# Whole numbers in the quantised layer, its up product in the second pass, and constants prepared ahead of each stage

### What is the reference?

```python
def _L2_ffn_ref(x, w_gate, w_up, w_down):
    def act_qdq(x):                      # one scale for the whole tensor
        scale = jnp.maximum(jnp.max(jnp.abs(x)) / 32767.0, 1e-12)
        return jnp.clip(jnp.round(x / scale), -32768.0, 32767.0) * scale
    def fixed_qdq_u16(x):
        return jnp.clip(jnp.round(x * 65536.0), 0.0, 65535.0) / 65536.0
    x = act_qdq(x)
    up = act_qdq(x @ lpbq_dequant(w_up).T)       # 4-bit weights, a scale per 32
    gate = act_qdq(x @ lpbq_dequant(w_gate).T)
    sig = fixed_qdq_u16(jax.nn.sigmoid(gate))
    gate = act_qdq(gate * sig)
    o = act_qdq(gate * up)
    return o @ lpbq_dequant(w_down).T
```

### What was edited?

In the quantised layer, values stay whole numbers and the scales are multiplied into later constants. Pass A makes the gate product only; the up product for the maximum is made in pass B. ScalarE takes rounding steps over from VectorE, buffers go from two to three or four, and the hardware loops become unrolled passes in written orders. The maximum of the layer's input is taken sample by sample in the loop of `part_1b` (`f2.amax`). Constants are loaded and prepared earlier: the expert weights during `part_1a`, those of the loop of `part_1b` and the 4-bit weights beside the expert blocks (`prepare`), those of `part_3` beside pass A (`late`). The bias products at the start take bfloat16 thirds stacked on 96 rows in place of float32.

```diff
+ACT_2A = """
+    a.int
+"""
+DVE_2A = """
+    a.scale a.gate@2
+"""
+PE_2A = """
+    a.gate
+"""
+ACT_2B = """
+    b.sig@2 b.round b.tanh@1 b.int
+"""
+DVE_2B = """
+    b.gated@1 b.max@1 b.up b.clip
+"""
+PE_2B = """
+    b.gate b.up@1
+"""
+ACT_2C = """
+    c.up0 c.gated0 c.up1 c.int1 c.gated1
+"""
+DVE_2C = """
+    c.product1@1 c.max1@1 c.int0 c.product0 c.max0
+"""
+PE_2C = """
+    c.up0 c.up1
+"""
+ACT_2D = """
+    d.round
+"""
+DVE_2D = """
+    d.int d.add@1
+"""
+PE_2D = """
+    d.down
+"""
...
+    x1.stats@1 x2.score@5 f1.uq@4 x1.aggr@1 x1.rden@2 x2.x@6 x2.rden@5 f2.stats@6 f2.aggr@6 x1.x@2 x1.norm@1
+    f1.stats@2 f1.aggr@2 f2.norm@6 f1.x@4 x2.M@5 x2.stats@4 f1.norm@2 x2.aggr@4 f1.amax@2 f1.inv@2 f1.scale@2
+    x2.negM@5 f1.round@2 f1.xq@2 x2.norm@4 f1.silu@3 f1.uamax@3 f1.uclip@3 x1.max@1 x2.rsum@5 f1.urec@3 x2.hc@5
+    f1.uscale@3 x2.ehq@5 f2.amax@9 x1.z x2.max@4
...
+        shared["moe_loads"] = [
+            (shared["ln2_col"][:, 0:1], d["L0_ffn_ln2_w"]), (shared["ln2_col"][:, 1:2], d["L0_ffn_ln2_b"]), (shared["j_row"][:], d["block_row"]),
+            (w_gv.rearrange("p (e n) -> p e n", e=MOE0), d["L0_ffn_expert_wv"].rearrange("e c n -> c e n")),
+            (w_dn.rearrange("p (e k n) -> p e k n", e=MOE0, k=CHUNKS0), d["L0_ffn_expert_proj"].rearrange("e (k c) n -> c e k n", c=CH)),
+            (shared["w_up1"], d["L1_ffn_w1"]), (shared["w_dn1"], d["L1_ffn_w2"].rearrange("(k c) n -> c k n", c=CH)),
+        ]
...
+                if e == BATCH // 4:
+                    for dst, src in moe_loads:
+                        sp.dma_start(dst, src).then_inc(moe_in, 16)
...
+            pe.wait_ge(thirds_done, N_THIRDS)
+            for k in range(KEYS):
+                n, j = k // 32, k % 32
+                last = nc.tensor.matmul((xs, xp)[n // 2][:, n % 2, j * HEADS:(j + 1) * HEADS], bucket_bf[:, KEYS - 1 - k:KEYS - 1 - k + TOK],
+                                        emb_bf, start=True, stop=True)
...
+            then(nc.vector.tensor_copy(bucket_bf, bucket))
+            then(nc.vector.tensor_copy(emb_bf, emb))
+            for part in range(2):
+                for lower in range(part + 1, 3):
+                    at = slice(lower * BUCKETS, (lower + 1) * BUCKETS)
+                    then(nc.vector.tensor_tensor(emb[at, :], emb[at, :], emb_bf[at, :], ALU.subtract))
+                    then(nc.vector.tensor_copy(emb_bf[at, :], emb[at, :]))
...
+                if j == NB:
+                    sp.wait_ge(moe_in, 16 * len(moe_loads) + 64)
+                    for dst, src in weight_loads:
+                        sp.dma_start(dst, src).then_inc(weights_in, 16)
+                    for e in range(NC):
+                        load(e)
...
+                nc.vector.tensor_reduce(xmax[:, e:e + 1], xnT_all[:, e * TOK:(e + 1) * TOK], X_AXIS, ALU.max, apply_absolute_value=True).then_inc(dve_done, DVE_M.did("f2.amax", e))
...
+            def prepare():
...
+                blocks_in = w_rows.rearrange("p m (b i) -> p (m b) i", i=QBLOCK)
+                per_block = [128, 3 * FF2 // QBLOCK, QBLOCK]
+                then(nc.vector.tensor_reduce(w_s[:], blocks_in, X_AXIS, ALU.max, apply_absolute_value=True))
+                then(nc.vector.tensor_scalar(w_s[:], w_s[:], 1.0 / 7.0, 1e-12, ALU.mult, ALU.max))
+                then(nc.vector.reciprocal(w_inv[:], w_s[:]))
+                then(nc.vector.tensor_tensor(blocks_in, blocks_in, w_inv[:].unsqueeze(2).to_broadcast(per_block), ALU.mult))
+                then(nc.vector.tensor_scalar(blocks_in, blocks_in, ROUND, None, ALU.add))
+                then(nc.vector.scalar_tensor_tensor(blocks_in, blocks_in, ROUND, w_s[:].unsqueeze(2).to_broadcast(per_block), ALU.subtract, ALU.mult))
+                assert steps == SETUP_C
+            preparation = prepare()
+            def beside(name, j):
+                if name == "b.act" and j >= 2 * NB:
+                    next(preparation, None)
...
+            go_through(DVE_L, dict(b=blocks), beside)
...
+        late_loads = [
+            (before, d["before"]), (L["w_txt"][:], d["L3_xattn_Ws"]), (L["w_feat"][:], d["L3_xattn_W"]), (L["w_gate"][:, 0:1], d["L3_xattn_Wcw"]), (L["w_gate"][:, 1:2], d["L3_xattn_Wcb"]),
+            (L["b_gate"][:, 0:1], d["L3_xattn_bcw"].to_broadcast([128, 1])), (L["b_gate"][:, 1:2], d["L3_xattn_bcb"].to_broadcast([128, 1])),
...
+            def pass_a(i):
+                pe.wait_ge(act_a, ACT_LA.value("a.int", i))
+                if i >= 2:
+                    pe.wait_ge(dve_a, DVE_LA.value("a.gate", i - 2))
+                hidden(i % 2, 1, i).then_inc(pe_a, PE_LA.did("a.gate", i))
+            def pass_b(i):
+                if i >= 1:
+                    pe.wait_ge(act_b, ACT_LB.value("b.round", i - 1))
+                hidden(0, 1, i).then_inc(pe_b, PE_LB.did("b.gate", i))
+                if i >= 1:
+                    pe.wait_ge(dve_b, DVE_LB.value("b.up", i - 1))
+                hidden(1, 0, i).then_inc(pe_b, PE_LB.did("b.up", i))
+            def pass_c(p):
+                for n in range(2):
+                    if p >= 1:
+                        pe.wait_ge(act_c, ACT_LC.value(f"c.up{n}", p - 1))
+                    hidden(n, 0, 2 * p + n).then_inc(pe_c, PE_LC.did(f"c.up{n}", p))
+            def pass_d(i):
+                pe.wait_ge(dve_d, DVE_LD.value("d.int", i))
+                if i >= 2:
+                    pe.wait_ge(dve_d, DVE_LD.value("d.add", i - 2))
+                for b in range(SB):
+                    for k in range(NCH):
+                        last = nc.tensor.matmul(acc[i % 2][:, 0, b * TOK:(b + 1) * TOK], stage[i % NBUF][:, k * TTILE + b * TOK:k * TTILE + (b + 1) * TOK],
+                                                wT[:, 2, k * CH:(k + 1) * CH], start=(k == 0), stop=(k == NCH - 1))
+                last.then_inc(pe_d, PE_LD.did("d.down", i))
...
+            def pass_a(i):
+                at = xnT_all[:, i * TTILE:(i + 1) * TTILE]
+                act.wait_ge(dve_a, DVE_LA.value("a.scale", i))
+                nc.scalar.activation(at, at, ACT.Identity, bias=round_col[:, 2:3]).then_inc(act_a, ACT_LA.did("a.int", i))
+            def pass_b(i):
+                s = i % NBUF
+                act.wait_ge(pe_b, PE_LB.value("b.gate", i))
+                if i >= NBUF:
+                    act.wait_ge(dve_b, DVE_LB.value("b.gated", i - NBUF))
+                nc.scalar.activation(stage[s][:], acc[0][:].rearrange("p k t -> p (k t)"), ACT.Identity, scale=sc[:, 8:9], bias=round_col[:, 0:1]).then_inc(act_b, ACT_LB.did("b.round", i))
+                act.wait_ge(act_b, ACT_LB.value("b.round", i))
+                nc.scalar.activation(stage[s][:], stage[s][:], ACT.Identity, bias=round_col[:, 2:3]).then_inc(act_b, ACT_LB.did("b.int", i))
+                act.wait_ge(act_b, ACT_LB.value("b.int", i))
+                nc.scalar.activation(other[s][:], stage[s][:], ACT.Tanh, scale=col2[:, 7:8]).then_inc(act_b, ACT_LB.did("b.tanh", i))
+                act.wait_ge(act_b, ACT_LB.value("b.tanh", i))
+                nc.scalar.activation(other[s][:], other[s][:], ACT.Identity, scale=32768.0, bias=round_col[:, 1:2]).then_inc(act_b, ACT_LB.did("b.sig", i))
+            def pass_c(p):
+                for n in range(2):
+                    act.wait_ge(pe_c, PE_LC.value(f"c.up{n}", p))
+                    if p >= 1:
+                        act.wait_ge(dve_c, DVE_LC.value(f"c.product{n}", p - 1))
+                    nc.scalar.activation(stage[n][:], acc[n][:].rearrange("p k t -> p (k t)"), ACT.Identity, scale=sc[:, 5:6], bias=round_col[:, 0:1]).then_inc(act_c, ACT_LC.did(f"c.up{n}", p))
+                    if n == 1:
+                        act.wait_ge(act_c, ACT_LC.value("c.up1", p))
+                        nc.scalar.activation(stage[n][:], stage[n][:], ACT.Identity, bias=round_col[:, 2:3]).then_inc(act_c, ACT_LC.did("c.int1", p))
+                    if p >= 1:
+                        act.wait_ge(dve_c, DVE_LC.value(f"c.product{n}", p - 1))
+                    nc.scalar.activation(other[n][:], hid[2 * p + n], ACT.Identity, scale=sc[:, 11:12], bias=round_col[:, 0:1]).then_inc(act_c, ACT_LC.did(f"c.gated{n}", p))
+            def pass_d(i):
+                s = i % NBUF
+                if i >= NBUF:
+                    act.wait_ge(pe_d, PE_LD.value("d.down", i - NBUF))
+                nc.scalar.activation(stage[s][:], hid[i], ACT.Identity, scale=sc[:, 15:16], bias=round_col[:, 0:1]).then_inc(act_d, ACT_LD.did("d.round", i))
...
+                then(nc.vector.tensor_copy(L["before_bf"][:], before))
...
+            def beside(name, i):
+                if name == "a.gate":
+                    next(making, None)
...
+            def pass_a(i):
+                at = xnT_all[:, i * TTILE:(i + 1) * TTILE]
+                nc.vector.tensor_scalar(at, at, sc[:, 1:2], ROUND, ALU.mult, ALU.add).then_inc(dve_a, DVE_LA.did("a.scale", i))
+                dve.wait_ge(pe_a, PE_LA.value("a.gate", i))
```

(146 more changed lines are left out.)

628 lines of the change are left out of this document (255 added, 373 removed).

### What did one profiled run look like?

How to read it: one execution, slowest core, us unless ns; L and a number is a source line. 1 busy time by engine, 2 the same in 40 slices (tenths; PEclk the granted TensorE clock), 3 DMA queues, 4 the chain that set the end, 5 groups by cost and what they waited for, 6 DMA issues and landing times. The chain is left out here.

```text
span 3390.2 us, 79261 instructions
## 1 busy us (share of the span) xinstructions
PE 2830.3 (83%) x28170; PEld 2046.0 (60%) x28170; DVE 2746.5 (81%) x7387; ACT 2382.4 (70%) x6529; POOL 839.0 (25%) x1436
## 2 busy tenths in 40 slices
PE   6899999999998499799999949655368888888887
PEld 5666666666666266467777734224356766677766
DVE  2889988998898244599999966887379999999995
ACT  2899999999998255367777720431079999999995
POOL 0233233323332100145555410000022222222221
PEclk9999999999999599799999969777779899998897
DMA  1011111111111111111111100001200000000000
GB/s 44 18 32 34 33 31 32 33 35 31 32 32 29 60 40 43 35 29 34 34 34 34 32 18 0 0 0 37 74 4 14 15 16 14 14 14 14 15 16 8
DMA packets 173529, 90.18 MB, mean 27 GB/s; under 512 B 43971, under 2 KB 169541, under 8 KB 173156
## 3 DMA queue, kind: packets, MB, share of 16 engines
q1 hardware_dynamic: 160612, 72.67, 7.9%
q0 software_dynamic: 4096, 8.40, 0.8%
q10 hardware_dynamic: 8448, 4.20, 0.4%
HBM read 42.86 MB, written 42.34 MB: 25 GB/s over the span
## 5 line engine op out<-in xcount | busy, mean ns | idle before, releaser
L2158 DVE TENSOR_TENSOR th<-tf 128x2048 f32<-128x2048 f32 x256 | 584.2, 2282 | 11.5 <-PE p_rho L2060 7.9
L2005 ACT ACTIVATE th<-th 128x2048 f32<-128x2048 f32 x256 | 488.8, 1910 | 6.6 <-DVE th L2158 6.6
L597 ACT ACTIVATE probf<-probf,colf 128x128 f32<-128x128 f32 x1024 | 314.5, 403 | 0.0
L2060 PE MATMUL p_rho<-th,w_row 128*32 128x128 f32 x8192 | 301.3, 285 | 13.1 <-ACT th L2005 13.1
L567 ACT ACTIVATE prob<-prob,col 128x77 f32<-128x77 f32 x1024 | 270.0, 352 | 4.6 <-DVE col L847 4.6
L2016 ACT ACTIVATE tl<-tf 128x128 f32<-128x128 f32 x832 | 256.8, 390 | 0.0
L1671 PE MATMUL acc<-xnT_all,wT 128*128 x384 | 196.7, 676 | 63.3 <-ACT stage L1711 34.8
L2060 PEld LDWEIGHTS p_rho<-th,w_row 128*32 128x32 f32 x8192 | 229.2, 113 | 28.2 <-ACT th L2005 17.9
L1671 PEld LDWEIGHTS acc<-xnT_all,wT 128*128 128x128 f32 x384 | 82.0, 218 | 175.7 <-issue 169.5
L743 PE MATMUL fp<-ident,probf 128*128 128x128 f32 x1024 | 143.2, 285 | 27.6 <-ACT ygf L604 25.3
L2121 PE MATMUL p_f<-w_exp,xm 128*128 128x128 f32 x1024 | 165.9, 328 | 0.0
(11 more groups left out here) (422 smaller groups left out, 8004.7 us busy)
## 6 DMA issues: line engine op xcount, KB each, us to landing
rows<-zeros SPq DMA_DIRECT2D x64, 256.0 KB, 2.4
cxT<-in_ctxT SPq DMA_DIRECT2D x128, 38.5 KB, 2.0
xb<-rows SPq DMA_DIRECT2D x67, 64.0 KB, 1.8
rows<-yb SPq DMA_DIRECT2D x67, 64.0 KB, 1.6
x<-in_x SPq DMA_DIRECT2D x64, 64.0 KB, 1.8
x_mid<-x SPq DMA_DIRECT2D x64, 64.0 KB, 1.5
z<-x_mid SPq DMA_DIRECT2D x64, 64.0 KB
x_next<-z SPq DMA_DIRECT2D x64, 64.0 KB, 1.5
```

The source lines that it names most:

```text
L597: last = nc.scalar.activation(scores, scores, ACT.Exp, bias=colf[s][:, 16 + HALF * hf + h:17 + HALF * hf + h])
L2005: nc.scalar.activation(b[:], b[:], ACT.Tanh).then_inc(act_done, ACT_L.did(f"t{c}.tanh", e))
L2060: last = nc.tensor.matmul(p_rho[r][ROWS * b:ROWS * (b + 1), 0:TOK], w_row[:, ROWS - 1 - a:2 * ROWS - 1 - a], tanh[:, k, :], start=(a == 0) ...
L2158: nc.vector.tensor_tensor(th[i % NT][:], tf[s][:, n * KT:(n + 1) * KT].unsqueeze(2).to_broadcast([128, KT, TOK]), tf[s][:, FEAT:FEAT + TOK ...
```

### How long did it take before?

| | us |
|---|---|
| median of 3 runs | 3394.85 |
| the profiled execution's own time | 3392.01 |
| its span | 3390.2 |
| busy in the span: PE, DVE, ACT, POOL | 2830.3, 2746.5, 2382.4, 839.0 |
| bias products at the start end, by the start of the last group and its length | 41.55 + 2.72 |
| DVE waits at the start of `part_1b` for the expert weights | 19.87 |
| one stretch of the loop of `part_1b`, 1500 to 1510: PE, DVE, ACT busy | 9.81, 9.61, 7.49 |
| the quantised layer, first hidden product to last addition | 2034.36 to 2421.56 |
| in it 2150 to 2270: PE, DVE, ACT busy | 63.33, 106.60, 46.52 |
| the last loop, first product | 2464.73 |

### Did it help?

The edit saved 5.7% of the run time.

The changed kernel took 3207.06 us (median of 4 runs, 3199.49 to 3210.65) against 3397.66 us of the kernel before on the same chip: a ratio of 0.9433, 95% interval 0.9409 to 0.9458. The profiled executions differ by 3390.2 - 3208.9 = 181.3 us of span; the changed kernel's was the slowest of its four. A joint is the stretch from the end of one stage to the first product of the next.

A forecast was written before the change was run, and what follows sets the result against it. No single engine was taken to bound the kernel, a row of stages: joints -105 us, quantised layer -90 us and the loop before it +8 us summed to -187 us, giving 3208 us, range 3165 to 3245.

The forecast's parts named there:

- The layer's first pass: Quantised layer, first pass: 32 to 16 tiles halves VectorE's 56.3 us of maxima and 31.3 us of waiting, -41 us.
- The second pass: Quantised layer, second pass: VectorE gives two steps of about 1 us a tile, gets a 1.76 us maximum; +4 us with filling.
- The third pass: Quantised layer, third pass: loses the rounding of 15.6 us and half of the next step, -18 us.
- the fourth: Quantised layer, fourth pass: with three buffers products run ahead, TensorE's 61.3 us is the bound, -35 us.
- The five joints: Start and stretches between stages: constants loaded and prepared earlier or in one bfloat16 pass; -25, -20, -22, -29, -9: -105 us.
- The second loop: Loop before the quantised layer: one 0.29 us maximum more for each of 64 samples, new step order included, +8 us.
- The step that failed: At the joints: most waiting is loading and preparing constants, done earlier beside other work; no cost entered for the loops there.

### Why was the prediction right, and where it was not?

The forecast was 3208 us and 3207.06 us was measured, but that closeness is partly luck: terms of the sum that were too pessimistic by some 30 us met a cost of 34.5 us that it left out.

The main cause is that the stages of the quantised layer and the joints between all stages stopped leaving the engines idle: the layer went from 387.2 to 293.3 us, the five joints (the start and the four between stages) from 182.6 to 60.9 us, and 34.5 us were given back in the first loop and the expert blocks. With only the stages ahead of the quantised layer changed, the kernel took 3362.27 us against 3396.92 us of before, 1.0% of the 5.7%; the rest lies in the layer and the two joints around it. With those two joints put back as before, the layer still took 289.9 us, so its gain is its own.

- *The layer's first pass, forecast -41 us with only the gate product left in it.* It fell by 41.1 us. The forecast halved VectorE's maxima and waits; the pass hung on TensorE, busy 85.4 of 88.0 us before and 44.5 of 46.7 after, and half its products went, so the number is the same. With the up product put back there alone, the first pass took 88.1 us again and the layer 38.7 us more; the kernel took 3232.75 us, 25.7 us more, with its four runs 24 us apart. So of the layer's 93.9 us some 39 come from the moved product that the change names.
- *The second pass, forecast +4 us with the up product in it.* It was 0.9 us shorter. Two of VectorE's steps, of about 1 us each, went to ScalarE, and the maximum of 1.75 us came instead. VectorE was busy 98.2 of 115 us and ScalarE 96.1, so the two bound it almost alike: taking the up product and its maximum out again won 4 us, where 16 maxima last 28. Even this 4 us is no more than the pass varies: with the same instructions it took 111.2 us in another run, where the granted clock stood at 1.00 in its first 5 us and not at 0.50.

A turn of that pass, in the timeline of DVE and then of ACT:

```profile
2088.18 1.75 DVE L1947 TENSOR_REDUCE tmax<-acc 128x1 f32<-128x1536 f32 x1
2089.85 0.95 DVE L1950 TENSOR_SCALAR other<-other 128x1536 f32<-128x1536 f32 x1
2090.83 1.76 DVE L1953 TENSOR_TENSOR hid<-stage,other 128x1536 f32<-128x1536 f32 x1
2092.62 1.75 DVE L1956 TENSOR_REDUCE tmax<-hid 128x1 f32<-128x1536 f32 x1
2094.29 1.75 DVE L1947 TENSOR_REDUCE tmax<-acc 128x1 f32<-128x1536 f32 x1
```

```profile
2089.33 1.63 ACT L1820 ACTIVATE stage<-acc,round_col,scales 128x1536 f32<-128x1536 f32 x1
2090.86 1.56 ACT L1826 ACTIVATE other<-stage,stats 128x1536 f32<-128x1536 f32 x1
2092.32 1.56 ACT L1823 ACTIVATE stage<-stage,round_col 128x1536 f32<-128x1536 f32 x1
2093.79 1.56 ACT L1829 ACTIVATE other<-other,round_col 128x1536 f32<-128x1536 f32 x1
2095.44 1.63 ACT L1820 ACTIVATE stage<-acc,round_col,scales 128x1536 f32<-128x1536 f32 x1
```

Both engines come round in 6.11 us without a wait worth naming on either. The steps that ScalarE took over were VectorE's cheap kind: 0.95 us there, 1.56 us on ScalarE, while the products and maxima that stayed take 1.75 us for the same 1536 elements. The Trainium skill says so in "VectorE: DVE Perf Modes", section "The perf-mode tier table (the rule you actually need)": on float32 in SBUF a step with one tensor runs at twice the rate, one with two tensors or a reduction does not. The trace agrees (0.95 against 1.75 us). Work was therefore moved at a loss of 0.6 us a step. ScalarE had room for it, being busy 48.9 of 113 us in that pass before; the moved steps were not put back alone.

- *The third pass, forecast -18 us, and the fourth, -35 us.* They fell by 18.4 and 33.6 us. In the fourth, TensorE was named as the next bound; half of VectorE's 27.8 us of waiting there ended with the load of its other input instead (14.4 us).
- *The five joints, forecast -105 us with a barrier and a first load of about 10 us left in each.* They gave 121.7 us. This term was too small by 17 us, most at the start (-33.7 us against -25) and at the joints before and after the layer (-27.3 against -22, -35.5 against -29), while the joint before the second loop gave less (-14.9 against -20). At the start the bias products had been read as some 30 us; they lasted 33.0 and now 2.2. The joints kept 7.7 to 17.1 us.
- *The second loop, forecast +8 us for one more maximum of 0.29 us a sample on an engine that was 96% busy.* The term did not come: the loop took 574.9 us against 575.5, and 575.4 with the maximum taken out again in the same new order of steps. TensorE was busy 81.2 of 83 us in it before and after, and VectorE's busy time rose only from 79.2 to 79.9 us though the ten maxima in that stretch last 2.8: in the new order the spans of its steps overlap more.
- *The step that failed: constants loaded "earlier beside other work", counted as free.* The first loop became 18.0 us longer and the expert blocks 16.5 us. With the early loads spread out, one or two at a time, and the preparation beside the blocks begun later to match, the kernel took 3187.31 us against 3207.06, the first loop lost its one step of 23.9 us among steps of 16.2, and the expert blocks took 220.6 us in place of 235.6. The bursts cost about 8 us in the one and 15 us in the other, in two ways: a store that took 11.6 us to land, in place of 1.6, behind 3.5 MB and four transfers in small pieces, and 16 us in which the one issuing engine did nothing but issue 39 transfers, followed by 6.2 us at a granted clock of 0.52. The remaining 10 us of the first loop lie at its two ends, where the granted clock differed (below), between runs with the same loads.

The Trainium skill states in "DMA: Bandwidth & Descriptors", section "Issuing engines are not separate DMA queues", that all issuers share the same 16 DMA engines and that issuing from several saves only sequencer time, "usually small relative to the DMA itself". The first stall agrees with the sharing (DMA engines at 100% between 345 and 355 us); in the second the 16 us of the sequencer (the part of SyncE that issues) held the next block's rows back, which is not small beside a block of 3.2 us, so here the measurement decides. Issuing from another engine was not tried.

### What carries over to other kernels?

Cost a moved operation by the engine that is idle in the stage it moves to, not by its length: the same product cost 41 us in one pass and a few in the next. Preparation can be hidden beside a busy loop almost free on the computing engines (the layer's first pass took 46.7 us with it and 45.8 without, the expert blocks 235.6 with the steps on the 4-bit weights and 235.5 without), but its transfers share a queue with the loop's own loads, so issue them a few at a time. Check a total that comes out right stage by stage: here joints that gave 17 us more than forecast, and 8 and 5 us charged to the second loop and the second pass that did not come, cancelled a missing cost of 34.5 us.

### What did the runs show of the hardware?

The first loop varied by 10 us with the same instructions in it. Its first eight samples took 123.6 us in the changed kernel and 125.6 us with only the first half changed, but 118.2 to 118.4 us in the three other experiments with the same start, and 118.7 us in the kernel before. The windows of the changed kernel (window and its length, busy us and instructions of PE, PEld, DVE, ACT, POOL, then granted clock, DMA share and GB/s) show the slow ones:

```profile
31.90:46.90 15.00, 10.89 (x89) 7.48 (x92) 5.89 (x18) 8.40 (x24) 1.95 (x3) 0.77 0.00 1
46.90:61.90 15.00, 11.87 (x78) 9.59 (x71) 7.33 (x23) 7.11 (x24) 1.25 (x2) 0.57 0.00 1
61.90:76.90 15.00, 13.05 (x82) 8.27 (x81) 9.62 (x22) 8.62 (x27) 2.24 (x3) 0.61 0.01 1
76.90:91.90 15.00, 14.05 (x143) 10.31 (x142) 12.37 (x30) 12.84 (x38) 2.94 (x4) 0.90 0.01 1
```

For some 30 us TensorE ran mostly at the lower of its two levels (1.2 of 2.4 GHz) after a start with gaps, and reached the full clock only then. In the same four windows of the kernel with the loads spread out, one of the quick starts, the granted clock was 0.77, 0.77, 1.00 and 1.00. The tail of that loop likewise took 91.7 to 92.7 us in four traces and 97.5 to 97.6 us in two (the changed kernel and the one with the up product put back). There the clock fell earlier: some 84 to 70 us before the loop's end it was 0.67 in the changed kernel and 1.00 before the change. The layer's second pass shows the same on a smaller scale: 115.5 us with a clock of 0.50 in its first 5 us, 111.2 us with 1.00. A difference of 10 us between single executions can therefore go with the clock alone, with no edit behind it, and one of 4 us even in a single stage.
